# New order of the operands of the first FFN phase, and M made in eight PSUM banks, in a transformer layer on eight cores

## What was changed

The operands of a group are made in the order 0, 3, 4, 6, 1, 2, 5 instead of 0 to 6, in other slots j, the sums apart from the low parts; the four quarters of x of a later group are loaded one by one in the last slots of a group. The last transposes of group 0, the loads of W1 and the reload of the last residual tile stand in another order in SyncE's queue. M is made in eight banks (p0 to p7). VectorE makes the low parts of the first M in three runs with the norm and low part of the second half of q between them, and O waits for the low parts of M chunk by chunk. The steps of the quantization of W2 fall on other pairs. The parts of the diff that are cut follow from these (the new helpers' use in the scalar and vector programs).

```diff
@@ -157,7 +157,7 @@
     out, k = [], 0
     for P in range(NPAIR):
         g, j = divmod(P, NJ)
-        n = 0 if P < 6 else (1 if 2 <= j <= 12 else 2)
+        n = 0 if P < 6 else (1 if j < (12 if g else 14) else 2)
         n = min(n, NQOP - k)
         out.append(range(k, k + n))
         k += n
@@ -406,7 +406,10 @@
 
     PB = [ps(f"p{i}") for i in range(8)]
     p0, p1, p2, p3, p4, p5, p6, p7 = PB
-    mbank = (p4, p5, p6, p7)
+    def m_bank(si, k):
+
+        return PB[(((4, 0, 4, 0), (0, 4, 4, 0))[si][k // 4]) + k % 4]
+
 
     def mk(name):
         g = nc.semaphore(name)
@@ -544,36 +547,39 @@
 
         return 4 * n + 2 * r + min(k, 2) if n < 2 else 8 + 3 * (2 * (n - 2) + r) + k
 
+    X_ORDER = (0, 3, 4, 6, 1, 2, 5)
+
+    def x_pos(g, i):
+
+        return NPROD * g + X_ORDER.index(i)
+
     def hi_slot(g, i):
 
         if g == 0:
-            return {0: (xth[0], d_xh[0], 16), 4: (xsh[0], d_xs, 32), 6: (xsh[1], d_xs, 32), 1: (xth[1], d_xh[1], 16),
-                    2: (xth[0], d_xh[0], 32), 3: (xth[1], d_xh[1], 32), 5: (xth[0], d_xh[0], 48)}[i]
-        k = NPROD * (g - 1) + i
+            return {0: (xth[0], d_xh[0], 16), 3: (xth[1], d_xh[1], 16), 4: (xsh[0], d_xs, 32), 6: (xsh[1], d_xs, 32),
+                    1: (xth[0], d_xh[0], 32), 2: (xth[1], d_xh[1], 32), 5: (xsh[0], d_xh[0], 48)}[i]
+        k = x_pos(g - 1, i)
         return xth[k % 2], d_xh[k % 2], (48, 32)[k % 2] + 16 * (k // 2 + 1)
 
     def lo_slot(g, i):
 
+        k = x_pos(g, i)
         if g == 0:
-            return (xtl[0], xtl[1], xsl[0], xsl[1])[i % 4], d_xl[i % 2], 16 * (i // 2 + 1)
-        k = NPROD * (g - 1) + i
+            return (xtl[0], xtl[1], xsl[0], xsl[1])[k % 4], d_xl[k % 2], 16 * (k // 2 + 1)
+        k -= NPROD
         return xtl[k % 2], d_xl[k % 2], (64, 48)[k % 2] + 16 * (k // 2 + 1)
 
-    def hi_count(g, i):
-
-        return NPROD * g + ((0, 4, 6, 1, 2, 3, 5).index(i) if g == 0 else i) + 1
-
-    X_LO = (2, 4, 5, 7, 8, 9, 10)
-
     def hi_slots(g):
 
-        return (2, 4, 6, 8, 10, 12, 13) if g == 0 else (1, 3, 5, 7, 9, 11, 13)
+        return (4, 5, 7, 9, 11, 12, 13) if g == 0 else (1, 2, 4, 6, 8, 9, 11)
 
     def lo_slots(g):
 
-        return (3, 5, 7, 9, 11, 13, 14) if g == 0 else (2, 4, 6, 8, 10, 12, 14)
-
-    SUM_SLOTS = (1, 2, 4, 8)
+        return (4, 6, 8, 10, 11, 12, 13) if g == 0 else (1, 3, 5, 7, 8, 10, 11)
+
+    def sum_slots(g):
+
+        return (3, 5, 7, 9) if g == 0 else (0, 2, 4, 6)
 
     def tiles(u):
 
...
@@ -667,25 +678,30 @@
             e.dma_start(out=w1s[:, j, :, :, :].rearrange("p o c f -> p o (c f)"),
                         in_=w1t[j, :, :, :]).then_inc(d_w1[j // 4], 16)
 
-        def load_quarters(g):
-            for b in range(2):
-                e.wait_ge(d_x1b[b], 16 * (2 * g + 2))
+        def load_quarter_x1(g, i):
             if g:
                 e.wait_ge(v_xo, 7 * g)
             else:
                 e.wait_ge(t_x, 7 * 2 * NM)
+            dh, th = divmod(i, 2)
+            t = 4 * g + 2 * th
+            e.dma_start(out=xq[i][:], in_=x1bd[t:t + 2, :, 512 * dh:512 * dh + 512].rearrange("s p d -> p s d")
+                        ).then_inc(d_xq[i], 16)
+
+        def load_quarters(g):
+            for b in range(2):
+                e.wait_ge(d_x1b[b], 16 * (2 * g + 2))
             for i in range(4):
-                dh, th = divmod(i, 2)
-                t = 4 * g + 2 * th
-                e.dma_start(out=xq[i][:], in_=x1bd[t:t + 2, :, 512 * dh:512 * dh + 512].rearrange("s p d -> p s d")
-                            ).then_inc(d_xq[i], 16)
+                load_quarter_x1(g, i)
...
@@ -792,20 +808,25 @@
         load_xt(0, 0)
         load_xt(0, 1)
         for n in range(NM):
+            if n == 1:
+                turn_q_hi(0, 0)
+                load_wo(0, range(6, 7))
+                turn_q_lo(0, 0)
+                load_wo(0, range(7, 8))
             if 1 <= n < NM - 2:
                 load_x(NM + n + 2)
-            if n == 1:
-                load_wo(0, range(6, NP))
             if n == NM - 1:
                 load_quarters(0)
             if n == 1:
-                turn_q(0, 0)
                 turn_q(0, 1)
             if n == NM - 1:
                 turn_hi(0, 0)
                 turn_q(n, 0)
+                turn_hi(0, 3)
+                turn_lo(0, 0)
                 turn_hi(0, 4)
                 turn_hi(0, 6)
+                turn_hi(0, 1)
                 load_xt(n, 0)
                 turn_q(n, 1)
             elif n:
@@ -819,22 +840,21 @@
                 load_ksrep(1)
             if n == 7:
                 load_wo(1, range(4))
-        turn_lo(0, 0)
-        turn_hi(0, 1)
+        turn_lo(0, 3)
+        turn_hi(0, 2)
+        turn_lo(0, 4)
         for r in range(2):
             e.wait_ge(d_qt[r], QT0 + 32 * NM)
-        for j in range(4):
+        for j in range(2):
             load_w1(j)
+        turn_hi(0, 5)
+        turn_lo(0, 6)
+        load_xt(NM - 1, 1)
         turn_lo(0, 1)
-        turn_hi(0, 2)
-        turn_hi(0, 3)
         turn_lo(0, 2)
-        load_xt(NM - 1, 1)
-        turn_lo(0, 3)
-        turn_lo(0, 4)
-        turn_hi(0, 5)
         turn_lo(0, 5)
-        turn_lo(0, 6)
+        for j in range(2, 4):
+            load_w1(j)
         e.wait_ge(t_o, 2 * NM)
         for j in range(4, 8):
             load_w1(j)
@@ -842,8 +862,16 @@
             g, j = divmod(P, NJ)
             if P == 0:
                 load_quarters(1)
-            elif j == NJ - 1 and g + 2 < NG:
-                load_quarters(g + 2)
+            elif j >= (12 if g else 14) and g + 2 < NG:
+                if j == (12 if g else 14):
+                    for b in range(2):
+                        e.wait_ge(d_x1b[b], 16 * (2 * (g + 2) + 2))
+                for i in (range(j - 12, j - 11) if g else range(2 * (j - 14), 2 * (j - 13))):
+                    load_quarter_x1(g + 2, i)
+            if g + 1 < NG and j in hi_slots(g):
+                turn_hi(g + 1, X_ORDER[hi_slots(g).index(j)])
+            if g + 1 < NG and j in lo_slots(g):
+                turn_lo(g + 1, X_ORDER[lo_slots(g).index(j)])
...
@@ -988,6 +1013,8 @@
             if n == 0:
                 e.wait_ge(d_wkq[i], 32)
             e.wait_ge(v_xl, n_xl(NM + n) + X_NEED[i])
+            if n == NS + 1 and i == 0:
+                e.wait_ge(v_ml, 16 + 4)
             if i == 0:
                 e.wait_ge(v_ke, n_ke(NM - 1, 6)) if n == 0 else e.wait_ge(v_qe, 6 * (n - 1) + 4)
             elif i == 1 and n:
@@ -1048,9 +1075,15 @@
             for k in ks:
                 pr, hf = divmod(k, 2)
                 n = 16 * si + k
-                if si and k in (0, 2):
-                    e.wait_ge(v_o, 4 * (NS - 1) + k + 2)
-                if k >= 4:
+                if si == 0 and k == 4:
+                    e.wait_ge(v_qe, 6 * 2)
+                elif si == 0 and k >= 8:
+                    e.wait_ge(v_ml, n - 7)
+                elif si and k in (0, 12):
+                    e.wait_ge(v_qe, 6 * (NS + 1 + k // 12))
+                elif si and k in (4, 6):
+                    e.wait_ge(v_o, 4 * (NS - 1) + k - 2)
+                elif si and 8 <= k < 12:
                     e.wait_ge(v_ml, n - 3)
                 if k == 0:
                     e.wait_ge(d_wo6, 16 * (10 if si else 6))
...
@@ -1073,8 +1106,8 @@
                 e.wait_ge(v_o, 4 * (n - 1) + 2 * r + 2)
             pa, pb, qh, ql = PB[4 + 2 * r], PB[5 + 2 * r], qTh[r], qTl[r]
             for c in range(NP):
-                if n % NS == 0 and c in (0, NP - 1):
-                    e.wait_ge(v_ml, 16 * si + (14 if c == 0 and r == 0 else 16))
+                if n % NS == 0 and r == 0 and (c == 0 or c >= 5):
+                    e.wait_ge(v_ml, 16 * si + max(10, 2 * c + 2))
                 sp = c == NP - 1
                 e.matmul(pa[:, :], qh[:, c, :], mh[:, c, 0:512], start=(c == 0), stop=False)
                 e.matmul(pb[:, :], qh[:, c, :], mh[:, c, 512:1024], start=(c == 0), stop=False)
...
@@ -1527,16 +1560,16 @@
         x_operand_hi(0, 0)
         q_exp(NM - 1, 1)
         q_hi(NM - 1, 0)
+        x_operand_hi(0, 3)
         x_operand_hi(0, 4)
         x_operand_hi(0, 6)
+        x_operand_hi(0, 1)
         q_hi(NM - 1, 1)
         ln1_sum(NM - 2, 0)
-        x_operand_hi(0, 1)
         ln1_rest(NM - 2, 0)
         x_operand_hi(0, 2)
-        x_operand_hi(0, 3)
+        x_operand_hi(0, 5)
         ln1_sum(NM - 2, 1)
-        x_operand_hi(0, 5)
         ln1_rest(NM - 2, 1)
         for P in range(NPAIR):
             g, j = divmod(P, NJ)
...
@@ -2457,9 +2490,11 @@
         q_lo(0, 0)
         q_c21(1)
         q_c12(1)
-        m_lo(0, range(16))
+        m_lo(0, range(10))
         q_norm(0, 1)
+        m_lo(0, range(10, 12))
         q_lo(0, 1)
+        m_lo(0, range(12, 16))
         q_bias(1, 0)
         q_max(1, 0)
         q_bias(1, 1)
@@ -2515,11 +2550,13 @@
                 x_lo(w, 1)
                 x_lo(w, 3)
             q_c21(n)
+            if n == NS + 1:
+                q_c12(n)
```

(99 more changed lines are left out.)

## The program it belongs to

```python
q, k, v = (heads(x @ W.T + b) for W, b in ((Wq, bq), (Wk, bk), (Wv, bv)))
qk, kk = exp(q - max(q)), exp(k - max(k))                  # over the 64 columns of a head
kv = einsum('bhsd,bhse->bhde', kk, v)
den = einsum('bhqd,bhd->bhq', qk, sum(kk, over s)) + 1e-6
x = layernorm(x + (einsum('bhqd,bhde->bhqe', qk, kv) / den) @ Wo.T + bo)
Wq1, Wq2 = quantize(W1), quantize(W2)                      # to -1, 0, 1
h = relu(x @ Wq1.T + b1)
out = layernorm(x + h @ Wq2.T + b2)
# x: (16, 2048, 1024) float32; 16 heads of 64; 4096 hidden columns
```

## Where the time went without the edit

| what | before |
|---|---|
| time of three runs, us | 2995.24, 3142.46, 2908.82 |
| profiled execution: time, us | 2916.21 |
| profiled execution: span of its slowest core, us | 2914.7 |
| TensorE (PE) busy | 2844.8 us, 98% |
| VectorE (DVE) busy | 2117.5 us, 73% |
| ScalarE (ACT) busy | 881.8 us, 30% |
| GpSimd (POOL) busy | 473.6 us, 16% |
| share of TensorE in the chain that ended last | 85% |

### Its profile

The page is one execution under the profiler, slowest core; times in us unless marked ns, Lnnn a source line. Parts: engine busy times, 40 slices in busy tenths (PEclk is TensorE's granted clock), DMA queues, the critical chain, the costliest instruction groups (busy, mean ns, idle before and its releaser), DMA issues.

```text
span 2914.7 us, 48941 instructions; the slowest of 8 cores (2891.2 to 2914.7 us)
## 1 busy us (share of the span) xinstructions
PE 2844.8 (98%) x17496; PEld 1641.0 (56%) x17496; DVE 2117.5 (73%) x2629; ACT 881.8 (30%) x1495; POOL 473.6 (16%) x410
## 2 busy tenths in 40 slices
PE   8999999999999999999999899999999999999998
PEld 3444444444444444447888788888854444444443
DVE  7866688988888788875666566665667777767673
ACT  4444301104333333344334334343311111111112
POOL 0001133330111101111111011111121212121120
PEclk9999999999999999999999999999999999999999
DMA  7577633355444534369768776765543333333331
GB/s 203 178 224 234 206 106 119 113 183 153 116 116 114 162 87 109 102 166 251 196 160 182 166 199 166 195 180 149 209 167 130 130 130 130 130 130 130 130 130 44
DMA packets 349420, 446.49 MB, mean 153 GB/s; under 512 B 198832, under 2 KB 264384, under 8 KB 339200
## 3 DMA queue, kind: packets, MB, share of 16 engines
q1 hardware_dynamic: 313600, 312.54, 38.9%
q0 software_dynamic: 35584, 130.84, 13.4%
HBM read 270.29 MB, written 126.89 MB: 136 GB/s over the span
## 4 chain that ended last, share of the span: by engine, by line
PE 85%; DVE 6%; DMA 3%; issue 3%; SPq 1%; ACT 1%; DVEq 0%; POOL 0%; ACTq 0%; POOLq 0%
PE p L1163 13%; PE p L1164 13%; PE p L1118 12%; PE p L1120 12%; PE p L942 8%; PE p L945 8%; PE p L944 8%; PE p L1079 1%; PE p L1083 1%; PE p L1082 1%; PE p L1084 1%; PE p L1080 1%; PE p L1081 1%; PE p L1016 1%; SPq L596 1%
## 5 line engine op out<-in xcount | busy, mean ns | idle before, releaser
L1118 PE MATMUL p<-boph,w1s 128*128 128x256 bf16 x3584 | 788.6, 273 | 20.8 <-DMA bopl<-xtl 8.9
L1120 PE MATMUL p<-bopl,w1s 128*128 128x256 f16 x3584 | 788.6, 273 | 0.0
L1118 PEld LDWEIGHTS p<-boph,w1s 128*128 128x128 fp8e4 x3584 | 351.5, 98 | 72.7 <-issue 30.6
L1120 PEld LDWEIGHTS p<-bopl,w1s 128*128 128x128 fp8e4 x3584 | 351.4, 98 | 41.0
L1163 PE MATMUL p<-w2b,fS 128*128 128x512 fp8e4 x768 | 291.1, 379 | 2.5 <-DVE rb L2274 2.5
L1164 PE MATMUL p<-w2b,lS 128*128 128x512 fp8e4 x768 | 291.1, 379 | 0.0
L1163 PE MATMUL p<-w2b,fA 128*128 128x512 fp8e4 x512 | 194.0, 379 | 0.0
L1164 PE MATMUL p<-w2b,lA 128*128 128x512 fp8e4 x512 | 194.0, 379 | 0.0
L2130 DVE TENSOR_TENSOR lA<-fA 128x2048 f16<-128x2048 f32 x48 | 139.7, 2911 | 60.2 <-DMA fA<-hd 60.2
L2130 DVE TENSOR_TENSOR lS<-fS 128x2048 f16<-128x2048 f32 x64 | 169.7, 2651 | 4.8
L945 PE MATMUL p<-wqT_,xlo 128*128 128x512 bf16 x448 | 169.8, 379 | 0.0
(11 more groups left out here) (332 smaller groups left out, 5672.4 us busy)
## 6 DMA issues: line engine op xcount, KB each, us to landing
hd<-st POOLq DMA_DIRECT2D x128, 512.0 KB, 7.4
fA<-hd SPq DMA_DIRECT2D x64, 1024.0 KB, 7.5
gsl<-w1r SPq DMA_DIRECT2D x32, 512.0 KB, 5.1
gsl<-w2r SPq DMA_DIRECT2D x32, 512.0 KB, 5.6
wsl<-w1r SPq DMA_DIRECT2D x32, 512.0 KB, 3.5
xt<-xtm SPq DMA_DIRECT2D x32, 512.0 KB, 4.0
x1bd<-x POOLq DMA_DIRECT2D x32, 512.0 KB, 3.7
xq<-x1bd SPq DMA_DIRECT2D x32, 512.0 KB, 10.2
```

The source lines that it names most:

```text
L1118: e.matmul(bank[:, 0:256], w1s[:, j, i, c, :], boph[g % 2][:, i, c::4, :], start=(not adds and c == 0), stop=False, skip_group_check=adds)
L1120: last = e.matmul(bank[:, 0:256], w1s[:, j, i, c, :], bopl[g % 2][:, i, c::4, :], start=False, stop=(c == 3), skip_group_check=adds)
```

## Expected

TensorE, working 98% of the span, was the bound. Savings of 2 and 3 us in M, 7 in the later groups and 1 at the FFN start made 13 us: from 2908.8 to 2896 us, range 2872 to 2985.

## On the chip

The kernel now needs 0.73% less time.

The changed kernel takes 2888.04 us (median of four runs, 2885.86 to 2890.93); the undisturbed runs of before lie at 2908.8 to 2912.0 us. The ratio is 0.9927, 95% interval 0.991 to 0.9944: 21 us less, 0.7%. Some runs are slower by some per cent, with a lower granted clock on half of the cores or on all, and times are compared without them.

What follows compares the result with a forecast made beforehand.

Steps and rivals of the forecast that it cites:

- the later groups: First FFN phase: low operands that end at slot 11 instead of 14 leave time before the next group; 7 us saved.
- the start of the FFN: First FFN pair: turned operands come earlier, but the last residual tile's reload queues behind more transposes; 1 us saved.
- The M term: Both products of M: the first saves 2 us, with its last chunk waiting for Wo, the second 3 us.
- its sentence on the slower side: FFN start: the reload and W1's third and fourth slab, later in SyncE's queue, hold the first pair 25 us; 2921 us.

Runs made afterwards that it cites:

- the part on M alone: Kernel before, with plain copies for its transposes, plus only the change's edits on M (eight banks, norm order, O waiting per chunk): ratio 0.9941, median 2895.66 us.

## Review

### Why the prediction found the direction and missed the size

The forecast was 2896 us, a gain of 13 us counted from the fastest run of before (2908.8 us). Measured were 2888.04 us, ratio 0.9927 (0.991 to 0.9944), and a gain of 21 us, 1.6 times the forecast one. The time lies in the range of 2872 to 2985 us, but the upper end of that range came from the spread of the runs of before and not from the terms of the sum.

**The main cause.** TensorE bounds the kernel, and the change took away idle time of TensorE in two places. In the stretch from the first product of M to the last O it took 9.0 us (620.2 to 611.2 us, medians of the cores). In the second to eighth group of the first FFN phase it took 18 us (702.6 to 684.7 us). The start of that phase gave nothing: the first group became 8.5 us shorter, and TensorE stood idle 10.1 us longer ahead of it.

Both were tested in twins of the two kernels, in which each transposing DMA is a plain copy. With the part on M alone, the stretch of M and O went from 620.6 to 611.8 us and the time fell by 9 us. The slots are the places in a group at which the next group's operands are summed, split, turned and their quarters of x loaded; with the old ones put back in the changed kernel's twin, the first FFN phase went from 784.6 us to between 793.6 and 805.7 us on the cores, and the fastest run from 2884.35 to 2898.32 us. The twin of before lost only some 10 us in the later groups (695.2 against 684.7 us), and it ran 8 us faster than the kernel before (ratio 0.9973, 0.9961 to 0.9986). So about 7 of the 18 us appear only where the operands are really transposed.

**The sum named the right places.** M, the later groups and the start of the FFN were the three terms, and no place outside them moved by more than 1.5 us.

**The later groups were the step that failed most: 7 us forecast, 18 measured.** The forecast booked one wait, 8.4 us for turned low operands on the slowest core, and neither the other cores' waits, nor shorter pauses, nor the clock. The stretches around that wait in the kernel before (us, PE busy, PEld busy, DVE busy, ACT busy, POOL busy, then PEclk, which is TensorE's granted clock as a share of 2.4 GHz, DMA share and GB/s):

```profile
1610.00:1620.00 10.00, 9.86 (x91) 8.50 (x89) 7.32 (x13) 3.62 (x7) 1.53 (x3) 1.00 0.56 120
1620.00:1630.00 10.00, 4.47 (x41) 3.75 (x39) 2.98 (x6) 2.03 (x4) 1.36 (x2) 0.83 1.15 165
1630.00:1640.00 10.00, 7.10 (x48) 5.65 (x49) 3.25 (x6) 1.62 (x2) 1.01 (x1) 0.65 0.94 275
```

After TensorE had stood idle, part of the next 10 us ran at the lower of its two levels, 1.2 GHz: a mean of 0.65. The pauses do not show in the list of waits. One of them, on the same core:

```profile
1543.82 0.27 PE L1120 MATMUL p<-bopl,w1s 128*128 128x256 f16 x1
1544.23 0.27 PE L1118 MATMUL p<-boph,w1s 128*128 128x256 bf16 x1
1544.34 0.27 PE L1120 MATMUL p<-bopl,w1s 128*128 128x256 f16 x1
```

The second matmul starts 0.41 us behind the first, the third 0.11 us behind the second, which is the usual distance. By the starts of its matmuls, each core lost 10 to 23 us in the second to eighth group: 3.0 to 12.2 us in listed waits, which stood mostly at the second and the fourth group; 5.5 to 6.0 us in 26 to 29 such pauses of 0.2 us on average, on every core; and up to 4.2 us in matmuls at the lower clock. After the change one pause of 0.3 us is left. With the old slots put back in the twin, 25 to 29 pauses of together 4.5 to 5.9 us were there again. On the slowest core the listed waits of the whole phase are 18.8 us (8.9 + 8.5 + 1.4), but the phase took 813.2 us, 28.7 us more than the 784.5 us that it takes after the change.

**The M term was too small: 5 us forecast, 9 measured.** The forecast gave the first M 2 us, because the eighth chunk of Wo, asked for behind a transpose, would hold the last chunk of M by some 4 us. That rested on the 7.55 us that the seventh chunk took to land before, on core 5. After the change the loads of x no longer stand ahead of these two chunks, and the transpose between them holds the queue for 1.22 us, where it held it for 4.63 us on core 5 before. The queue of core 7 after the change (start, us, instruction):

```profile
689.16 0.49 SPq L637 DMA_DIRECT2D wo<-wod  x1
689.74 1.22 SPq L669 DMA_TRANSPOSE qTl<-ql  x1
691.05 0.55 SPq L637 DMA_DIRECT2D wo<-wod  x1
```

The eighth chunk is asked for 1.9 us behind the seventh. The two land after 4.4 and 6.0 us, and TensorE waited for Wo 0.2 to 1.0 us on five cores and not at all on three. Set side by side by the same matmuls, the first M gave about 5 us and the second about 4 us (3 us forecast).

**The start of the FFN was sized right by luck.** The forecast gave it 1 us, because the reload of the last residual tile (the part of x to which the last O is added) would queue behind more transposes and hold the first pair. That reload came earlier: it was asked for 1.8 to 3.2 us ahead of the last O, before the change 0.8 to 1.2 us ahead of it on seven cores and 1.4 us behind it on one. What held the first pair was another load, the third and fourth slab of W1, for 9.6 to 12.7 us; the forecast named it only in its sentence on the slower side, with 25 us.

The two chains ended nearly together. On the eight cores VectorE's add of the last O, which follows the reload and a store, ended 0.2 to 0.9 us ahead of the first pair. With those slabs loaded early in the twin, the first pair started 1.3 us behind the last O, and then waited for turned operands and for VectorE's result behind that add; the time was 2886.25 us against 2885.59. In the one other order that was run, then, the start cost as much. The stretch has a DMA share of 0.94 to 1.01. That the DMA engines are full is what the rows show; that their load alone sets the 10 us was not tested by taking a transfer away.

**What stays open.** With the slots ended earlier alone, in the twin of before, the phase became 6.6 us shorter, and its time could not be told from the twin's. How the gain of the later groups divides between the distance of the turns from the group's end, VectorE's earlier sums, the single loads of the quarters of x and the moved W2 steps was not separated. With the old slots and the new order of the operands the later groups took 697.1 us, as long as in the twin of before (695.2 us), so the order alone gives nothing there. Why the transposes add some 7 us in the later groups was not tested.

### What to carry to other kernels

Where TensorE is busy 98% of the span, compare the whole stretch on every core with its unhindered length instead of counting the longest wait of the slowest core: here the listed waits of the phase were 18.8 us and the loss was 28.7 us. Short pauses that no list shows and the slower clock behind a wait make the difference. Before moving a load ahead, look at which chain ends next: here it ended less than 1 us earlier, and with the load moved ahead the time stayed the same. Operands for the next group that end three slots earlier took the waits away from the third group on; how much of that is the distance to the longest landing (15 us here) was not separated.

### What the runs showed of the hardware

Plain copies of the same bytes, in the same places of the queue, kept most of the waits of the 176 transposing DMAs, and the twin of before ran 8 us faster than the kernel before (ratio 0.9973, 0.9961 to 0.9986). In the changed kernel and its twin both have a median of 4.5 us to landing for the high operands on core 2. The Trainium skill, Advanced Engine Details and Errata, section X-Bar Transpose (TRN2), says that transposing DMAs on this chip are as fast as regular ones; the landing times agree, while the issue on the queue took 1253 ns against 595 ns.

In the kernel before, VectorE's product of q with the sum of k took 2.98 us on core 5, while GpSimd added the bias to two residual tiles; after the change, with that add moved behind it, it took 1.21 us on the same core:

```profile
699.61 4.65 POOL L2634 TENSOR_TENSOR xt<-xt,bo_r 128x1024 f32<-128x1024 f32 x2 [34.62 <-PE p L1065]
...
702.36 2.98 DVE L2040 TENSOR_TENSOR x<-qs,ksrep 128x1024 f32<-128x1024 f32 x1
```

```profile
689.17 1.21 DVE L2073 TENSOR_TENSOR x<-qs,ksrep 128x1024 f32<-128x1024 f32 x1
...
696.66 5.64 POOL L2676 TENSOR_TENSOR xt<-xt,bo_r 128x1024 f32<-128x1024 f32 x2 [38.77 <-DVE ql L2087]
```

The Trainium skill, SBUF — State Buffer, section Who interferes with whom, says that a VectorE instruction with two SBUF inputs contends with a GpSimd instruction that reads SBUF. The trace agrees, with 2.98 against 1.21 us for the same product. Which of the two pays differs by core: before the change the product took 1.66 to 3.29 us on six cores, with 4.6 us for GpSimd's two adds, and 1.22 and 1.31 us on cores 0 and 1, where the two adds took 5.7 and 5.6 us.
